# A gated feed-forward over two batches as a block product of seven partial products

**Profiler page.** How to read it: one execution, slowest core, us unless ns; L and a number is a source line. 1 busy time by engine, 2 the same in 40 slices (tenths; PEclk the granted TensorE clock), 3 DMA queues, 4 the chain that set the end, 5 groups by cost and what they waited for, 6 DMA issues and landing times.

```text
span 1721.0 us, 33874 instructions
## 1 busy us (share of the span) xinstructions
PE 1684.4 (98%) x11140; PEld 1427.3 (83%) x11140; DVE 945.5 (55%) x1899; ACT 710.8 (41%) x2627; POOL 504.2 (29%) x408
## 2 busy tenths in 40 slices
PE   5999999999999999999999999999799999999999
PEld 5999999999999877777777777777577777777776
DVE  7554444444443566666666666666654444444442
ACT  4222222222222777777777777777611111111110
POOL 5131122112211555555555555555310000000000
PEclk9999999999999999999999999999999999999999
DMA  7755655566557865555566666556422222222110
GB/s 262 241 176 171 212 187 158 168 205 200 158 161 212 245 165 146 146 146 146 154 157 155 156 156 163 156 146 179 149 74 74 73 73 73 73 73 69 69 69 37
DMA packets 155493, 251.08 MB, mean 146 GB/s; under 512 B 18146, under 2 KB 106082, under 8 KB 155459
## 3 DMA queue, kind: packets, MB, share of 16 engines
q1 hardware_dynamic: 155458, 250.63, 49.8%
HBM read 170.86 MB, written 79.72 MB: 146 GB/s over the span
## 4 chain that ended last, share of the span: by engine, by line
PE 94%; DVE 3%; DMA 2%; ACT 1%; issue 0%; SPq 0%; POOL 0%; ACTq 0%; DVEq 0%
PE bank L585 30%; PE bank L644 21%; PE bank L707 21%; PE bank L609 7%; PE bank L598 6%; PE bank L625 4%; PE bank L678 2%; PE bank L691 2%; PE bank L714 2%; PE bank L713 1%; DMA queries<-q_ring_lo 1%; ACT probs L812 0%; DVE wide_lo L893 0%; DMA raw_x<-in_x_t 0%; DMA cT_raw<-in_ctx 0%
## 5 line engine op out<-in xcount | busy, mean ns | idle before, releaser
L812 ACT ACTIVATE probs<-bank,neg_max 128x128 f32<-128x128 f32 x1024 | 362.8, 366 | 189.2 <-DVE neg_max L1040 189.0
L1275 POOL TENSOR_TENSOR probs<-probs,inv_sum 128x512 f32<-128x512 f32 x256 | 266.7, 1042 | 353.4 <-DVE inv_sum L1046 353.4
L585 PE MATMUL bank<-xT_hi,wide_hi 128*128 128x256 f32 x1024 | 292.9, 286 | 8.0 <-DVE k_out_lo L933 3.6
L585 PE MATMUL bank<-xT_hi,wide_lo 128*128 128x256 f32 x1024 | 291.4, 285 | 0.0
L585 PE MATMUL bank<-xT_lo,wide_hi 128*128 128x256 f32 x1024 | 291.4, 285 | 0.0
L1037 DVE TENSOR_REDUCE row_max<-bank 128x4 f32<-128x512 f32 x256 | 175.8, 687 | 94.2 <-PE bank L598 94.2
L812 ACT ACTIVATION_READ_ACCUMULATOR probs<-bank,neg_max 128x1 f32 x1024 | 207.7, 203 | 0.0
L585 PEld LDWEIGHTS bank<-xT_hi,wide_hi 128*128 128x128 f32 x1024 | 198.3, 194 | 8.8 <-DVE k_out_lo L933 3.8
L585 PEld LDWEIGHTS bank<-xT_hi,wide_lo 128*128 128x128 f32 x1024 | 198.4, 194 | 0.0
L585 PEld LDWEIGHTS bank<-xT_lo,wide_hi 128*128 128x128 f32 x1024 | 198.2, 194 | 0.0
L789 ACT ACTIVATE q_ring_hi<-bank,bq_col 128x256 fp32r<-128x256 f32 x128 | 60.6, 475 | 332.8 <-PE bank L585 324.6
(11 more groups left out here) (128 smaller groups left out, 3609.7 us busy)
## 6 DMA issues: line engine op xcount, KB each, us to landing
q_stack<-queries SPq DMA_DIRECT2D x96, 512.0 KB, 6.9
cT_raw<-in_ctx SPq DMA_DIRECT2D x32, 512.0 KB, 6.5
x_nat<-in_x SPq DMA_DIRECT2D x32, 512.0 KB, 6.7
raw_x<-in_x_t SPq DMA_DIRECT2D x32, 512.0 KB, 6.9
queries<-q_ring_hi SPq DMA_DIRECT2D x64, 256.0 KB, 2.6
queries<-q_ring_lo SPq DMA_DIRECT2D x64, 256.0 KB, 2.6
raw_x<-in_x SPq DMA_DIRECT2D x32, 512.0 KB, 8.4
attended<-x_out SPq DMA_DIRECT2D x32, 512.0 KB, 7.9
```

The lines of the kernel that those rows point to most:

```text
L585: mm = nc.tensor.matmul(out, weights, data, start=(r == 0), stop=(r == GROUP_MM - 1))
L812: ins = nc.scalar.activation(m.probs[s % 4][:, j, :], m.score_ps[s % 2][:, j * P:(j + 1) * P], ACT.Exp, bias=m.neg_max[:, s, j:j + 1], sca ...
L1275: nc.gpsimd.tensor_tensor(m.probs[s % 4][:, :, :], m.probs[s % 4][:, :, :], m.inv_sum[:, s, :].unsqueeze(2).broadcast_to([P, GROUPS, P]), ...
```

**Timings so far.**

| what | value |
|---|---|
| median of 3 runs | 1724.64 us (1722.74 to 1725.97) |
| the profiled execution | 1722.75 us, span 1721.0 us |
| TensorE busy | 1684.4 us (98%) |
| VectorE, ScalarE, GpSimd busy | 945.5, 710.8, 504.2 us |
| chain that ended last, TensorE's share | 94% (the product of the feed-forward, L707, 21%) |
| busy in 1360 to 1500 us: TensorE, VectorE, ScalarE, GpSimd | 140.00, 61.95, 20.65, 5.50 us |
| busy in 1240 to 1290 us: TensorE | 48.29 us of 50 |
| granted clock in both stretches | 1.00 |
| VectorE, difference of a 128x1024 piece of the weight (L893, 1218 to 1300 us) | 1.33 us mean |
| ScalarE, copy of a 128x512 bank (L868, 1218 to 1300 us) | 0.60 us mean |

**Computes.**

```python
x = x + tanh(g_xattn[0]) * xattn(layernorm(x), ctx, ctx, ...)
# feed-forward: one linear layer with low-rank adapters of rank 16, chosen by batch
z = layernorm(x)                                  # 32 x 128 x 1024
y = einsum('bsd,od->bso', z, weight) + bias       # weight 1024 x 1024
lo = einsum('bsr,bor->bso', einsum('bsd,brd->bsr', z, A[adapter(b)]), B[adapter(b)])
x = x + tanh(g_ffn[0]) * (y + where(use_lora(b), lo, 0))
```

**Modification.** Two batches are taken at once. With the two batches' rows above each other, the normed rows form blocks a11, a12 (first batch, inner halves) and a21, a22 (second batch); the weight has four blocks likewise. The four output blocks are made from seven products of 128 x 512 x 512 (Winograd's form): A11, A12 and A22 take a block of the rows, and S1 = a21+a22, S2 = S1-a11, S3 = a11-a21, S4 = a12-S2 are sums of them. Each product is 12 matmuls; A12 adds to A11's bank, S4 to S1's, A22 to S3's. ScalarE copies three products, times the gate, to SBUF; VectorE makes a second sum from S2; GpSimd adds these parts to x in eight additions of 128x512 and makes the four operand sums. VectorE and ScalarE split the sums.

The weight is loaded by blocks into seven operands. S1, S3, S2 and A22 are differences or sums made on VectorE, and each operand is split. Two of the loads are put where the weights of the output projection lie, so they start when that projection is done. The transposes and the norm are made for pairs, and tiles move.

The diff, cut to its core (loads, then TensorE, ScalarE, VectorE and GpSimd):

```diff
+A11, S1, A12, S4, S3, S2, A22 = PRODUCTS = range(7)
+PRODUCT_BANK = (0, 1, 0, 1, 2, 3, 2)
+SECOND = (A12, S4, A22)
+BLOCK_BANK = (0, 1, 2, 4)
+SUMS = (S1, S3, S2, S4)
+ON_TURN = (A11, A12, A22)
+ADDITIONS = ((0, 0, None), (1, 1, None), (3, 1, None), (2, 2, None), (3, 2, 2), (1, 3, 1), (2, 3, 3), (3, 3, 4))
+PRODUCT_MM = KC // 2 * TERMS
...
+WF_SUMS = (S1, S3, S2, A22)
+WF_ORDER = (A11, A12, S1, S4, S3, S2, A22)
+
...
+    def load_wf(o):
+        first, second = {A11: ((0, 0), None), S1: ((0, 1), (0, 0)), A12: ((1, 0), None), S4: ((1, 1), None),
+                         S3: ((1, 1), (0, 1)), S2: ((0, 0), None), A22: ((1, 0), None)}[o]
+        for h in range(2):
+            _, _, full, other = wf_piece(m, o, h)
+            for tile, block in ((full, first), (other, second)):
+                if block is not None:
+                    k, n = block[0] * KC // 2 + 2 * h, block[1] * HALF
+                    sp.dma_start(tile, wf_v[:, k:k + 2, n:n + HALF]).then_inc(g.wf_loaded[2 * o + h], DMA)
...
+            load_wf(A11)
+            load_wf(A12)
         if a.at(BATCHES - 1):
-            load_x1(Step(0))
-            sp.wait_ge(g.scored, BATCHES * UNITS)
-            load_x1(Step(1))
-            load_wf(1)
+            load_x1(Step(0), 0)
+            load_wf(S1)
+            load_x1(Step(0), 1)
+            load_wf(S4)
         if a.at(BATCHES):
-            load_x1(Step(2))
+            sp.wait_ge(g.o_done, BATCHES * 2 - 1)
+            load_wf(S3)
+            load_wf(S2)
+            sp.wait_ge(g.o_done, BATCHES * 2)
+            load_wf(A22)
             store_x1(a + (-1))
...
-    def feed(b, h):
-        if not b.within(BATCHES):
-            return
-        if b.at(0):
-            pe.wait_ge(g.exp_done, BATCHES * UNITS)
-        need(pe, g.x2_lo, b.n * 2 + 2)
-        need(pe, g.out_ready, b.n * 2 + h - 1)
-        x2T = m.x2T[b.slot(2)]
-        for r in range(GROUP_MM):
+    def product(i, o):
+        if not i.within(PAIRS):
+            return
+        ps = m.f_ps[PRODUCT_BANK[o]]
+        if o in (A11, A12, A22):
+            need(pe, g.a_lo, i.n * 3 + ON_TURN.index(o) + 1)
+        else:
+            need(pe, g.s_lo, i.n * 4 + SUMS.index(o) + 1)
+        if o == A11:
+            if i.at(0):
+                pe.wait_ge(g.exp_done, BATCHES * UNITS)
+            need(pe, g.out_ready, i.n * 4 - 3)
+        if o == S1:
+            need(pe, g.out_ready, i.n * 4 - 2)
+        if o == S3:
+            if i.at(0):
+                pe.wait_ge(g.x1_ready, BATCHES * 2)
+            need(pe, g.out_ready, i.n * 4 - 1)
+        if o == S2:
+            need(pe, g.u2_ready, i.n)
+        if o in SECOND:
+            need(pe, g.copied, i.n * 3 + SECOND.index(o) + 1)
+        for r in range(PRODUCT_MM):
             k, term = divmod(r, TERMS)
-            if b.at(0) and r % (2 * TERMS) == 0:
-                pe.wait_ge(*wf_low(g.wf_lo, 4 * h + k // 2))
-            nc.tensor.matmul(m.f_ps[h][:, :], x2T[term // 2][:, k, :], m.wfs[h][term % 2][:, k, :],
-                             start=(r == 0), stop=False)
-        if b.at(0):
+            if i.at(0) and r % (2 * TERMS) == 0:
+                pe.wait_ge(g.wf_lo[k // 2], WF_ORDER.index(o) + 1)
+            mm = nc.tensor.matmul(ps[:, :], m.a_op[o][term // 2][:, k, :], m.w_op[o][term % 2][:, k, :],
+                                  start=(r == 0), stop=(r == PRODUCT_MM - 1 and o not in SECOND))
+        mm.then_inc(g.product, 1)
+    def lora_up(i, q):
+        if not i.within(PAIRS):
+            return
+        b, h = divmod(q, 2)
+        ps = m.f_ps[BLOCK_BANK[q]]
+        if i.at(0) and q == 0:
             pe.wait_ge(g.lb_lo, 1)
-        need(pe, g.u_lo, b.n + 1)
+        need(pe, g.u_lo, i.n * 2 + b + 1)
+        if q == 3:
+            need(pe, g.out_ready, i.n * 4)
         cols = slice(h * HALF, (h + 1) * HALF)
-        nc.tensor.matmul(m.f_ps[h][:, :], m.uT[:, :], m.lb_hi[:, cols], start=False, stop=False)
-        nc.tensor.matmul(m.f_ps[h][:, :], m.uT[0:LR + 1, :], m.lb_lo[0:LR + 1, cols], start=False,
+        nc.tensor.matmul(ps[:, :], m.uT[b][:, :], m.lb_hi[:, cols], start=(q == 3), stop=False)
+        nc.tensor.matmul(ps[:, :], m.uT[b][0:LR + 1, :], m.lb_lo[0:LR + 1, cols], start=False,
                          stop=True).then_inc(g.f_done, 1)
 
     def feed_forward(i):
-        lora_down(i)
-        feed(i, 0)
-        turn_x2(i + 1)
-        feed(i, 1)
+        product(i, A11)
+        lora_down(i, 0)
+        lora_down(i, 1)
+        product(i, S1)
+        product(i, A12)
+        lora_up(i, 0)
+        product(i, S4)
+        lora_up(i, 1)
+        turn_x2(i + 1, 0)
+        product(i, S3)
+        turn_x2(i + 1, 1)
+        product(i, S2)
+        product(i, A22)
+        lora_up(i, 2)
+        lora_up(i, 3)
 
...
+    def turned_x2(i, b):
+        if not i.within(PAIRS):
+            return
+        need(act, g.u_done, i.n * 2 - 1 + b)
+        need(act, g.s_full, i.n * 4)
         for f in range(2):
-            need(act, g.x2_turned, b.n * 2 + f + 1)
-            part = slice(4 * f, 4 * f + 4)
-            nc.scalar.activation(flat(m.x2T[b.slot(2)][0][:, part, :]), m.turn_ps[f][:, :], ACT.Copy).then_inc(g.x2_hi, 1)
-            nc.scalar.activation(flat(m.x2_full[b.slot(2)][:, part, :]), m.turn_ps[f][:, :],
+            need(act, g.x2_turned, i.n * 4 + 2 * b + f + 1)
+            nc.scalar.activation(rows_of(m.x2_full[b][:, 4 * f:4 * f + 4, :]), m.turn_ps[f][:, :],
                                  ACT.Copy).then_inc(g.x2_full, 1)
+            o = ((A11, A12), (None, A22))[b][f]
+            if o is not None and o != A22:
+                turned_high(i, o)
+    def turned_high(i, o):
+        if not i.within(PAIRS):
+            return
+        need(act, g.product, i.n * 7 - 7 + o + 1)
+        nc.scalar.activation(rows_of(m.a_op[o][0][:, :, :]), m.turn_ps[int(o != A11)][:, :], ACT.Copy).then_inc(g.a_hi, 1)
+    def sum_high(i, o):
+        if not i.within(PAIRS):
+            return
+        need(act, g.s_full, i.n * 4 + SUMS.index(o) + 1)
+        nc.scalar.activation(m.a_op[o][0][:, :, :], m.a_full[o][:, :, :], ACT.Copy).then_inc(g.s_hi, 1)
+    def copy_part(i, o):
+        if not i.within(PAIRS):
+            return
+        q = (A11, S1, S3).index(o)
+        need(act, g.product, i.n * 7 + o + 1)
+        if q == 0:
+            if i.at(0):
+                act.wait_ge(g.o_done, BATCHES * 2)
+            need(act, g.u2_ready, i.n)
+            need(act, g.added, i.n * 8 - 7)
+        else:
+            need(act, g.added, i.n * 8)
+        nc.scalar.activation(m.parts[q][:, :], m.f_ps[PRODUCT_BANK[o]][:, :], ACT.Identity,
+                             scale=m.tanhs[:, 1:2]).then_inc(g.copied, 1)
+    def feed_forward(i):
+        if i.at(0):
+            for o in SUMS:
+                sum_high(i, o)
+            turned_high(i, A22)
+        else:
+            turned_high(i, A22)
+        copy_part(i, A11)
+        copy_part(i, S1)
+        if i.at(0):
+            for o in (S3, S2):
+                for h in range(2):
+                    split_wf(o, h)
+        turned_x2(i + 1, 0)
+        copy_part(i, S3)
+        if i.at(0):
+            for h in range(2):
+                split_wf(A22, h)
+        turned_x2(i + 1, 1)
+        for o in SUMS:
+            sum_high(i + 1, o)
 
...
+    def wf_sum(o, h):
+        _, _, full, other = wf_piece(m, o, h)
+        dve.wait_ge(g.wf_loaded[2 * o + h], 2 * DMA if o in (S1, S3) else DMA)
+        if o in (S2, A22):
+            before = WF_SUMS[WF_SUMS.index(o) - 1]
+            dve.wait_ge(g.wf_full, WF_SUMS.index(before) * 2 + h + 1)
+            other = wf_piece(m, before, h)[2]
+        nc.vector.tensor_tensor(full, full, other, ALU.add if o == S2 else ALU.subtract).then_inc(g.wf_full, 1)
+    def split_wf(o):
+        hi, lo, full, _ = wf_piece(m, o, 0)
+        dve.wait_ge(g.wf_hi, WF_ORDER.index(o) * 2 + 1)
+        if o in (S3, S2):
+            dve.wait_ge(g.wf_full, WF_SUMS.index(o) * 2 + 3)
+        nc.vector.tensor_tensor(lo, full, hi, ALU.subtract).then_inc(g.wf_lo[0], 1)
 
...
+    def sum_low(i, o):
+        if not i.within(PAIRS):
+            return
+        n = SUMS.index(o)
+        need(dve, g.s_hi, i.n * 4 + n + 1)
+        if o in (S1, S2):
+            need(dve, g.s_full, i.n * 4 + SUMS.index(S2 if o == S1 else S4) + 1)
+        nc.vector.tensor_tensor(m.a_op[o][1][:, :, :], m.a_full[o][:, :, :], m.a_op[o][0][:, :, :],
+                                ALU.subtract).then_inc(g.s_lo, 1)
+    def second_sum(i):
+        if not i.within(PAIRS):
+            return
+        need(dve, g.product, i.n * 7 + S2 + 1)
+        need(dve, g.copied, i.n * 3 + 1)
+        need(dve, g.added, i.n * 8)
+        nc.vector.scalar_tensor_tensor(out=m.parts[3][:, :], in0=m.f_ps[PRODUCT_BANK[S2]][:, :], scalar=m.tanhs[:, 1:2],
+                                       in1=m.parts[0][:, :], op0=ALU.mult, op1=ALU.add).then_inc(g.u2_ready, 1)
+
...
     def feed_forward(i):
```

(219 more changed lines are left out.)

244 lines of the change are left out of this document (109 added, 135 removed).

**Forecast.** TensorE was taken to bound the feed-forward: 1724.6 - 44.6 (fewer matmuls) + 5 (both batches turned) + 8 (late x) + 8 (weight sums and splits) + 2 (tail) = 1703 us, range 1688 to 1719.

**Effect.** Change in run time: +0.7%.

The changed kernel took 1736.52 us (median of 4 runs, 1735.2 to 1737.86) against 1724.54 us before: ratio 1.007, 95% interval 1.0053 to 1.0087. It is slower, by 12 us. The profiled execution took 1736.71 us with a span of 1734.9 us.

A forecast was written before the change was run, and what follows sets the result against it.

The forecast's parts named there:

- The saving on TensorE: Feed-forward: 84 matmuls for two batches instead of 96, at 0.2325 us each, 2.79 us less a pair, 44.6 us over 16.
- In a steady pair the additions should hide: Steady pair: GpSimd's twelve operations take 14 to 18 of 26.2 us; chain of 10.5 us against 12.7 us of TensorE's work.
- The strongest way to the other side: Steady pairs: GpSimd operations slowed to 2 us, chain 2.7 us over TensorE's 12.7, gain gone, about 1745 us; slower: chance 0.06.
- The hand-over: Start of the feed-forward, first pair: about 5 us waiting for both batches, 8 for late x, 8 for sums and splits.
- the late x: First pair: second pair's x queues behind 15 us of weight loads; VectorE's adapter split waits, holding TensorE about 8 us.
- sums and splits of the weights: First pair: six sums of 1.33 us, splits, and GpSimd's three remainders of 2.6 us each, some 8 us more.
- 5 were forecast: Start of the feed-forward: the first pair's operand sums need both batches turned, about 5 us of waiting.
- the tail: End of the kernel: the longer tail of the last pair adds about 2 us.

**Why the prediction was wrong.**

1703 us was predicted, range 1688 to 1719, with 0.90 for faster. 1736.5 us was measured, 12 us slower than before.

**The main cause.** The fewer matmuls are real, but in a steady pair of batches GpSimd and VectorE take longer than TensorE. They hand work to each other in a cycle of 28.28 us a pair. TensorE alone would need 26.39 us, and two batches took 28.96 us before. With GpSimd's eight additions cut to one column the period fell to 26.39 us, all of the chain in it was TensorE's, and the kernel took 1704.0 us: the additions, in their place and size, cost 32.5 us, by what waits behind them and by VectorE's slowing beside them. The second cause is the preparation of the three late weight operands, their loads, sums and splits in the first pair: without it the kernel took 1714.2 us, so it costs 22.3 us. Without both it took 1684.7 us, 40 us below the kernel before.

**The saving on TensorE: right.** Twelve matmuls less were put at 2.79 us a pair, 44.6 us in all. By the period of 26.39 us in the run with the small additions it is 2.57 us a pair, 41 us for 16.

**"In a steady pair the additions should hide": the step that failed.** The prediction followed a chain of copy, two additions, two operand sums, two additions and one sum, 10.5 us, from TensorE's third product on, and set it against 12.7 us of TensorE's work. Two things were wrong.

- The chain did not begin at TensorE's product. In GpSimd's order the 1/sqrt for the norm of the next pair's second batch stands before the second and third addition. Those were ready, and waited behind it for VectorE's variance, so four additions followed it and not two: from the variance to the sum S2 12.3 us. From there VectorE needs 16.1 us to the next such variance. 28.4 us close without TensorE. With that one 1/sqrt moved behind two additions the period fell to 27.33 us and the kernel took 1719.6 us, faster than the kernel before at a ratio of 0.9969 (0.9956 to 0.9981).
- VectorE's leg was never added up, and would have been too short at the durations of the kernel before. Beside GpSimd's operations the norm takes 1.72 us and not 0.81, and the remainder of an operand sum has a median of 1.22 us and up to 1.79, and not 0.68. The same subtraction with one input in PSUM stays at 0.67 us beside GpSimd. At the unslowed durations (0.81 us for the first norm and not 1.68; 2.49 us for the four remainders, as in the run with small additions, and not 4.67) the cycle of 28.4 us would be about 25.4 us. That is an estimate which no run tests; by it the cycle would lie under TensorE's 26.39 us even with the 1/sqrt in its first place, so the order alone would not have made it too long.

**The strongest way to the other side** said that VectorE and GpSimd slow each other, but counted only GpSimd's side, 2 us for each operation and 1745 us in all. GpSimd's additions kept a median of 1.29 us; one addition and one sum of each pair took 1.72 and 1.80 us, behind S2 and so outside its leg of the cycle, and the four additions in that leg took 5.45 us, where twice the 2.53 us of two undisturbed ones is 5.06. It was mostly VectorE's slowing that counted. That 1745 us is closer to the measured time than the forecast is so in part by luck, for its price and its chain were others. A slower kernel was given a chance of only 0.06. That the slowing itself is on the path is shown by a pair of runs that differ only in where GpSimd makes its first addition: once behind the first 1/sqrt, beside a norm, 1719.6 us; once earlier, in time that GpSimd had free, 1730.7 us. There nothing waits for it, but VectorE's four remainders beside it took 5.77 us for 4.67. The move of the second 1/sqrt gave back 0.95 of the 1.9 us between 28.28 and 26.39, but it also freed the second norm. How the 1.9 us divide between the order of the queue and the slowing was not separated by a run; they share one cycle.

The Trainium skill says in "SBUF — State Buffer", section "Who interferes with whom", that VectorE and GpSimd share a pair of ports, that a VectorE instruction in a two-port mode, or one with two SBUF inputs while GpSimd reads SBUF, contends with GpSimd, and that the one that comes second is blocked. The traces agree for the two kinds that slowed (1.72 for 0.81 us, up to 1.79 for 0.68 us) and for the one with a PSUM input, which did not (0.67 us); that the norm runs in a two-port mode is not seen in them. By the rule that the second one blocks, GpSimd's 1.80 us for one sum beside VectorE's remainders, against some 1.28 us for its neighbours, belongs here too.

**The hand-over: right in kind, too small.** 8 us for the late x and 8 us for sums and splits of the weights were forecast, 16 us over a pair of 26.2. The first pair took 52.2 us, 26 over it. Without the late weights it took 29.0 us. In the changed kernel TensorE waited there 12.3 us for GpSimd's remainders of the weights and 1.9 us for VectorE's remainder, 14.2 us where 8 were forecast, and 4.0 us for VectorE's adapter split, behind x that came late, where 8 were forecast. Some 8 us are left. In 13.2 us of this pair the granted clock was 0.50, and one matmul followed another in 0.43 us instead of 0.23. By an estimate from these numbers that cost some 6 us, which the prediction left out. Without the late weights the clock stayed at 1.00. The same 1/sqrt had a part in it: GpSimd came to the first of these remainders only after it, and with it moved the first pair took 48.9 us.

**The account.** The forecast of 1703 us, and 14 x (28.36 - 26.17) = 31 us for the later pairs (1710.4 - 1313.3 = 397.1 us for 14), and 10 us in the first pair, give 1744 us. The feed-forward began 4 us later than before where 5 were forecast, and from the adapters' product of the last pair to the end it took 24.5 us where 28.5 was implied (32.1 us before from the same place, less 2.8 for the product that now stands ahead of it and 2.8 saved, and 2 for the tail): together 5 us less, 1739 us, against 1736.5 measured. The remaining 2.5 us are not explained.

**What to carry to other kernels.**

When work moves from a saturated engine to idle ones, follow each of their queues around a full period, from an instruction to the same one a period later, through every hand-over: if that cycle is longer than the saturated engine's new period, it sets the time, though each engine is busy well under 100%. Look in each in-order queue for an instruction that waits late and stands before work that is ready; here moving one of them was worth 17 us, or 9 us with another addition placed earlier. Price VectorE's norms from SBUF and its operations with two SBUF inputs beside GpSimd at the slowed durations, and do not expect that shifting GpSimd's work to its idle time helps before you see what VectorE does in that time.

**What the runs showed of the hardware.**

- One GpSimd operation of 128x512 moved beside VectorE's subtractions of two SBUF tensors made four of them 1.1 us longer together (5.77 for 4.67 us); beside a norm from SBUF of 128x1024 it adds 0.9 us (1.7 for 0.81). A VectorE subtraction from PSUM keeps 0.67 us beside it. GpSimd's own operation beside subtractions of two SBUF tensors took 1.72 to 1.80 us for 1.28.
- Within TensorE's waits of 4.0, 6.4 and 5.8 us in the first pair its granted clock fell, and it was 0.50 for the next 2.9 to 5.6 us of work; as a mean that is 0.66 to 0.69 in three of four stretches of 10 us. Without the late weights, with no wait of TensorE above 1.7 us, it was 1.00 in every stretch of 10 us from 1250 to 1310 us. The Trainium skill, "TensorE: Matmul & The Clock Gate", Part 1, describes such a fall from 2.4 to 1.2 GHz after idling; the stretches here agree.
